# Inverse softmax sums through DRAM: 4-byte pieces become 1 KB rows made by VectorE's transposes

### Which function is being tuned?

```
for block in (0, 1):                       # 32 groups in the first, 8 in the second
    h    = group_norm(x) * gamma + beta     # over a group's channels and all pixels
    q, k, v = Wq h + bq, Wk h + bk, Wv h + bv
    attn = softmax(q^T k * 128**-0.5)       # 1024 x 1024 per image, over the keys
    x    = x + Wo (attn v) + bo
```

### What does the change do?

- `inverses` holds, for each work, 32 rows of 1024 numbers. After the reciprocals VectorE makes `inv_rows` (`inverse_rows`): it reads each column of `inv_sum` 32 times over and transposes in blocks of 32x32. Partition 32 r + j then holds, for each tile t, the inverses of queries 128 t + 32 r to 128 t + 32 r + 31, the same for all 32 values of j.
- `write_inverses` writes `inv_rows`: each partition one piece of 1 KB, into row j at column 256 r. It waits for the new semaphore `inv_rows_ready`.
- `spread_inverses` reads the 32 equal rows four times, one row of 4 KB for each of the 128 partitions.
- In each row the numbers stand in the order (r, t, q) and not (t, r, q). `scaled_output` therefore reads `scale` in runs of 32 elements with strides; the other operands keep their addresses.
- SyncE spreads the inverses before it writes the halves of tile 0, and no longer after.
- The wait for the inverses' last write is moved from the reciprocals to `inverse_rows`. `output`, which adds to the image, is as it was.

```
--- before.py
+++ after.py
@@ -168,12 +168,13 @@
 
         planes = nc.dram_tensor("planes", [MOVED * (STEPS - MOVED_FROM), P, 2, N], U16, kind="Internal").ap()
         halves = [sb(f"halves{i}", [P, 2, N], U16) for i in range(PLANES)]
-        inverses = nc.dram_tensor("inverses", [STEPS, TILES, P], F32, kind="Internal").ap()
+        inverses = nc.dram_tensor("inverses", [STEPS, BLOCK, N], F32, kind="Internal").ap()
         scale = [sb(f"scale{i}", [P, N]) for i in (0, 1)]
         scaled = [sb(f"scaled{i}", [P, HALF]) for i in (0, 1)]
         neg_max = [sb(f"neg_max{i}", [P, TILES]) for i in (0, 1)]
         row_sum = [sb(f"row_sum{i}", [P, TILES]) for i in (0, 1)]
         inv_sum = [sb(f"inv_sum{i}", [P, TILES]) for i in (0, 1)]
+        inv_rows = [sb(f"inv_rows{i}", [P, TILES * BLOCK]) for i in (0, 1)]
 
         bn = sb("bn", [P, 2 * BN])
         mean_var = sb("mean_var", [P, 2])
@@ -221,6 +222,7 @@
         neg_max_ready = sem("neg_max_ready")
         exp_done = sem("exp_done")
         inv_sum_ready = sem("inv_sum_ready")
+        inv_rows_ready = sem("inv_rows_ready")
         inverses_written = [sem(f"inverses_written{i}") for i in (0, 1)]
         scale_loaded = [sem(f"scale_loaded{i}") for i in (0, 1)]
 
@@ -468,6 +470,10 @@
 
             return probs[b % 2][:, 0:MOVED, 2 * quarter * P:(2 * quarter + 2) * P].rearrange("p t (k q) -> p k t q", k=2)
 
+        def by_block(buffer):
+
+            return buffer.rearrange("p (t r q) -> p t r q", r=P // BLOCK, q=BLOCK)
+
         def by_keys(buffer):
 
             return buffer.rearrange("p (k t q) -> p k t q", k=2, t=MOVED)
@@ -522,23 +528,22 @@
 
             def write_inverses(b):
 
-                sp.wait_ge(inv_sum_ready, b + 1)
-                sp.dma_start(inverses[b].rearrange("t p -> p t"), inv_sum[b % 2][:, :],
-                             allow_slow_non_contiguous=True) \
+                sp.wait_ge(inv_rows_ready, b + 1)
+                sp.dma_start(inverses[b].rearrange("j (r c) -> r j c", c=TILES * BLOCK), inv_rows[b % 2][:, :]) \
                     .then_inc(inverses_written[b % 2], 16)
 
             def spread_inverses(b):
+
 
                 sp.wait_ge(inverses_written[b % 2], 16 * (b // 2 + 1))
                 wait(sp, out_scaled, 2 * (b - 1))
-                sp.dma_start(scale[b % 2][:, :],
-                             inverses[b:b + 1].rearrange("b t p -> b (t p)").broadcast_to([P, N])) \
+                sp.dma_start(scale[b % 2][:, :], inverses[b:b + 1].broadcast_to([P // BLOCK, BLOCK, N])) \
                     .then_inc(scale_loaded[b % 2], 16)
 
             for b in range(MOVED_FROM, STEPS):
                 write_inverses(b - 1)
+                spread_inverses(b - 1)
                 write_halves(b, 0)
-                spread_inverses(b - 1)
                 write_halves(b, 1)
                 fetch_transposed(b, 0)
                 write_halves(b, 2)
@@ -1265,9 +1270,16 @@
 
 
                 dve.wait_ge(exp_done, TILES * (b + 1))
-                if b > 1:
-                    dve.wait_ge(inverses_written[b % 2], 16 * (b // 2))
                 dve.reciprocal(inv_sum[b % 2][:, :], row_sum[b % 2][:, :]).then_inc(inv_sum_ready, 1)
+
+            def inverse_rows(b):
+
+
+                dve.wait_ge(inv_sum_ready, b + 1)
+                wait(dve, inverses_written[b % 2], 16 * (b // 2))
+                dve.transpose(inv_rows[b % 2][:, :].rearrange("p (t q) -> p t q", q=BLOCK),
+                              inv_sum[b % 2][:, :].rearrange("p (t q) -> p t q", q=1).broadcast_to([P, TILES, BLOCK])) \
+                    .then_inc(inv_rows_ready, 1)
 
             def low_probs_half(b, quarter, i):
 
@@ -1303,8 +1315,10 @@
                 if half == 0:
                     dve.wait_ge(scale_loaded[b % 2], 16 * (b // 2 + 1))
                 wait(dve, out_done, 2 * (b - 1) + half + 1)
-                part = slice(half * HALF, (half + 1) * HALF)
-                dve.tensor_tensor(scaled[half][:, :], ps_out[:, :], scale[b % 2][:, part], ALU.mult) \
+                tiles = slice(half * TILES // 2, (half + 1) * TILES // 2)
+                dve.tensor_tensor(by_block(scaled[half][:, :]), by_block(ps_out[:, :]),
+                                  scale[b % 2][:, :].rearrange("p (r t q) -> p t r q", r=P // BLOCK, t=TILES)[:, tiles],
+                                  ALU.mult) \
                     .then_inc(out_scaled, 1)
 
             def output(half, b):
@@ -1361,6 +1375,7 @@
                 low_values("v1", 1)
                 maxima(8, 1, 1, 0)
                 reciprocals(0)
+                inverse_rows(0)
                 statistics_of_half(2, two, 1)
                 row_terms("v2", 1)
                 low_values("v2", 1)
@@ -1385,6 +1400,7 @@
                         spread_sums(a + 1)
                     if a > 1 and slot == 0:
                         reciprocals(a - 1)
+                        inverse_rows(a - 1)
                     if a == 1 and slot in (3, 7):
                         scaled_output(slot // 4, 0)
                         output(slot // 4, 0)
```

### What did one profiled run look like?

The page is one execution under the profiler, slowest core; times in us unless marked ns, Lnnn a source line. Parts: engine busy times, 40 slices in busy tenths (PEclk is TensorE's granted clock), DMA queues, the critical chain, the costliest instruction groups (busy, mean ns, idle before and its releaser), DMA issues.

```text
span 370.4 us, 3909 instructions; the slowest of 8 cores (347.9 to 370.4 us)
## 1 busy us (share of the span) xinstructions
PE 272.7 (74%) x1305; PEld 222.9 (60%) x1305; DVE 223.3 (60%) x413; ACT 188.6 (51%) x306; POOL 116.5 (31%) x126
## 2 busy tenths in 40 slices
PE   7999727979579394898099659990799708990485
PEld 7888616857468373686088447870678607780374
DVE  3999217768478372785198438980498506960535
ACT  2497222668633684355376168731786226760431
POOL 4353304236601555017062164510753014400000
PEclk9999965999989799699679959997599966996599
DMA  7200999700998398998799739997379945996241
GB/s 199 87 1 13 28 94 257 120 0 15 94 191 173 42 35 85 252 140 17 26 159 220 78 33 77 213 186 19 38 140 229 118 46 57 219 232 46 16 113 57
DMA packets 76947, 38.56 MB, mean 104 GB/s; under 512 B 67840, under 2 KB 71936, under 8 KB 76928
## 3 DMA queue, kind: packets, MB, share of 16 engines
q1 hardware_dynamic: 76928, 38.32, 71.7%
HBM read 6.82 MB, written 16.81 MB: 64 GB/s over the span
## 4 chain that ended last, share of the span: by engine, by line
DMA 37%; PE 17%; SPq 17%; issue 16%; POOL 6%; DVE 3%; ACT 3%; ACTq 0%; POOLq 0%; DVEq 0%
DMA planes<-halves 19%; SPq L519 15%; DMA probs<-planes 10%; DMA inverses<-inv_sum 6%; DMA scale<-inverses 3%; POOL halves L629 3%; PE ps_out L891 2%; PE ps_out L892 2%; PE ps_out L893 2%; SPq L508 2%; PE ps_scores L864 2%; POOL probs_t_low L636 2%; PE ps_scores L975 2%; PE ps_scores L976 1%; PE ps_scores L978 1%
## 5 line engine op out<-in xcount | busy, mean ns | idle before, releaser
L891 PE MATMUL ps_out<-probs_t_high,v_high 128*128 128x512 f32 x124 | 57.5, 463 | 79.8 <-DVE g_low L1249 38.4
L797 ACT ACTIVATE probs<-ps_scores,neg_max 128x1024 f32<-128x1024 f32 x62 | 69.2, 1116 | 38.7 <-DVE neg_max L1259 36.6
L1259 DVE CUSTOM_DVE_ANT_0 ps_scores<-ps_scores,row_term 128x1024 f32<-128x1024 f32 x62 | 76.1, 1228 | 16.4 <-PE ps_scores L978 13.5
L891 PEld LDWEIGHTS ps_out<-probs_t_high,v_high 128*128 128x128 f32 x124 | 25.7, 208 | 88.9 <-issue 42.9
L629 POOL COPY halves<-probs 128x2048 uint16<-128x2048 uint16 (+1 forms) x35 | 53.6, 1551 | 50.5 <-ACT probs L797 46.6
L774 ACT ACTIVATE probs_t_high<-probs 128x1024 fp32r<-128x1024 f32 x27 | 28.4, 1055 | 67.4 <-DMA probs<-planes 64.2
L764 ACT ACTIVATE probs_t_high<-ps_trans 128x512 fp32r<-128x512 f32 x66 | 36.2, 596 | 41.6 <-PE ps_trans L997 31.5
L975 PE MATMUL ps_scores<-hn_s_high,g_high 128*128 128x512 f32 x122 | 53.7, 440 | 0.0
L893 PE MATMUL ps_out<-probs_t_high,v_low 128*128 128x512 f32 x124 | 53.2, 429 | 0.0
L892 PE MATMUL ps_out<-probs_t_low,v_high 128*128 128x512 f32 x124 | 53.1, 428 | 0.0
L976 PE MATMUL ps_scores<-hn_s_low,g_high 128*128 128x512 f32 x122 | 51.2, 420 | 0.0
(11 more groups left out here) (157 smaller groups left out, 359.5 us busy)
## 6 DMA issues: line engine op xcount, KB each, us to landing
planes<-halves SPq DMA_DIRECT2D x21, 512.0 KB, 8.4
scale<-inverses SPq DMA_DIRECT2D x8, 512.0 KB, 7.0
planes<-halves SPq DMA_DIRECT2D x14, 256.0 KB, 4.5
image<-in_x SPq DMA_DIRECT2D x3, 512.0 KB, 8.3
out<-image SPq DMA_DIRECT2D x3, 512.0 KB, 5.8
probs<-planes SPq DMA_TRANSPOSE x35, 7.5
image<-in_x SPq DMA_DIRECT2D x2, 256.0 KB, 2.8
w_raw<-in_weights SPq DMA_DIRECT2D x4, 128.0 KB, 5.3
```

The lines of the kernel that those rows point to most:

```text
L797: act.activation(probs[parity][:, tile, :], scores_banks(a, tile)[:, :], ACT.Exp, scale=-1.0, bias=neg_max[parity][:, tile:tile + 1], accu ...
L891: pe.matmul(ps, stationary[HIGH], moving[HIGH], start=start, stop=False)
L1259: dve.tensor_tensor_reduce(out=banks[:, :], in0=banks[:, :], in1=row_term[parity][:, tile:tile + 1].broadcast_to([P, N]), scale=-1.0, scal ...
```

### How fast was the old version?

| | |
|---|---|
| median of 3 runs | 374.1 us (372.39 to 375.07) |
| the profiled execution | 372.1 us, span of its slowest core (core 7) 370.4 us |
| spans of the 8 cores | 347.9 to 370.4 us |
| busy share: TensorE, VectorE, ScalarE, GpSimd | 74%, 60%, 51%, 31% |
| mean share of the 16 DMA engines | 71.7%, 38.56 MB in 76947 packets |

### What was expected?

DMA waiting for DRAM, jammed by 1024 4-byte writes, bounds each step's loop. Profiled 372.1 us - 74.2 (six turns) - 9 (opening) - 1 (end) + 0.5 (VectorE) = 288.4, median 290; range 271 to 322 at 80%.

### Did it help?

New time over old: 0.7705, so faster.

The changed kernel takes 287.98 us (median of 4 runs, 285.57 to 288.7) against 374.36 us before: a ratio of 0.7705, 95% interval 0.765 to 0.776. The profiled execution took 285.6 us.

The account below looks back on a forecast made before the run.

Parts of the forecast that it names:

- The jam and its cause: Inverse write: 1024 scattered 4-byte pieces jam DRAM for later transfers; with 1 KB pieces its report takes 3 us, not 19.3.
- Rival A: DRAM jams on all cores' 512 KB halves written together, not the 4-byte pieces; median 346 us, chance 12%.
- The halves' write: SyncE's 512 KB write of halves in each step takes 5.8 us, like other 512 KB stores, in place of 14.7.
- The turn: One step's loop between ScalarE's heads falls from 44.4 to 32 us; six turns save 74.2 us.
- The opening: Work 0's wait for its scale and ScalarE's remote stall shrink: 9 us less, between 5 and 13.
- The end: Last step's scaled output no longer waits for the scale: 1 us less, of 3.75 us idle VectorE.
- The scale's load: Spreading of the inverses, 512 KB, takes 5.8 us and lands about 9 us after the inverse write's issue.
- The order: SyncE's wait before the first halves costs nothing if the report comes within 9 us; earlier spreading relieves each step 2 us.
- VectorE: Eight transposes at 0.45 us each, mostly covered, put 0.5 us on the path; the strided multiply costs nothing extra.
- The clock: TensorE's granted clock is higher after the change, since TensorE stands less; no size given.
- Rival B: SyncE's queue: a still late inverse report holds the first halves; 17 us slower, median 392 us, chance 5%.
- Rival D: Engines bound the steps at 30 us each; median 271 us, the forecast's low end, within its 80%.

Follow-up runs that it names:

- the second and third group: Follow-up sets of four runs each, beside the kernel before at 385.94 and 384.02 us; the unaltered changed kernel took 280.61 and 281.37 us there.

### Why the prediction held, and where it did not

Forecast 290 us, range 271 to 322; measured 288. By its steps:

- **The jam and its cause**: right, and now shown. With the pieces gone reports come after 3.4 us (I took 3); with them put back, after 19.0. Rival A's halves, all written at the same time by all cores, do not jam by themselves.
- **The halves' write**: 5.35 us in step 3, forecast 5.8, but that is luck. I took the price of the stores of `out`; with a quick load of the scale the same halves land in 2.7 us (the run with the rows outermost), and here the slow load still runs beside them and doubles that.
- **The turn**: 30.85 us on core 7, forecast 32, before 44.4. But it is another bound. I made the turn out of the DMA loop, 31.6, and took the engines' 29.1 as a floor just below. The DMA loop got shorter than I priced: from the head at 126.05 to the halves 8.7 us, to the first load 5.35, and from there to the next head, which no longer waits, at most 16.9, where I had 18.5. The engines' floor was 1.8 us too low: the exponentials of tiles 2 to 7, 18.2 us apart in before, are 19.4 apart now (135.69 to 155.09). I had taken them from a step that began with a stall of 8.58 us, in which TensorE could run ahead; that this is the reason is likely and not shown.
- **The opening**: 14.0 us (78.40 against 64.36), forecast 9 and at most 13. ScalarE's stall for something remote went with the jam. **The end**: 2.4 us (25.8 against 23.5), forecast 1.
- **The scale's load**: mis-sized. I gave it 5.8 us; in the opening it takes 9.6 (issued at 35.64, used at 45.30). With the rows outermost it lands after 4.2 to 5.9 us (core 4). The missed cause is its outermost count of 4, which I had in the diff before me. It costs 1.5 to 1.7% of the time.
- **The order**: right that SyncE's new wait costs nothing, for the report is early. I gave it a relief of 2 us a turn; undone, beside the slow load, it costs 3.2%.
- **VectorE**: transpose 0.446 us (0.45), strided multiply 0.685 us, unchanged: right.
- **The clock**: forecast to be higher. On core 7 it is, 0.993 in place of 0.871; on core 3, which sets the time, it is 0.891 in place of 0.887.
- **The sum**: on core 7 it is 14.0 + 81.1 + 2.4 = 97.5 us against 83.7 forecast. On core 3 86.5 us are left. That the number is so close is luck: the fall of the clock took back what came beyond my forecast, most of it in the turns and the opening. Where no core lost clock, the same kernel takes 281 us and not 288.
- **Rival B** was priced at +17 us; in the kernel that tries its order the comparable execution is 1 us longer, the median of both 4. **Rival D** is what bounds the turns now, with 30.85 us and not 30.

### What carries over to other kernels?

Look at when a small DRAM write is reported, not at how long its packets take. A thousand pieces of 4 bytes that lie close together in DRAM hold the later transfers of the core, and by the pattern of the neighbours those of one more (not tried apart); write longer pieces, or lay the small ones apart, 64 bytes being enough here to take most of it away. And give a broadcast load an outermost count that uses all DMA engines: here that, or a single row, is worth 1.5 to 1.7% more than the change as it is. And when VectorE has to read the new layout, look at the stride: runs of 32 elements cost nothing here, single elements 8 apart made the multiply take 70% longer.

### What did the hardware show beyond that?

- 1024 pieces of 4 bytes, out of the DMA engines at once in the kernel before, were worth some 120, 57 or 9 us of kernel, only by how they lay in DRAM. By the rule of the Trainium skill ("DMA: Bandwidth & Descriptors", section Specifications) for transfers below 512 B, pieces of 32 bytes would be read, modified and written too; in the run with 128 of them none of it can be seen in the time.
- In the measurement of the result pairs of neighbouring cores lost clock while TensorE was hardly ever idle. Core 3 in the same stretch of time as core 7 above:

```profile
126.05:156.94 30.89, 30.89 (x140) 26.29 (x139) 25.86 (x47) 22.53 (x36) 16.67 (x16) 0.81 0.66 152
```

TensorE is busy throughout, at a mean granted 0.81 between the levels 1.2 and 2.4 GHz, and its turns take 32.8 us (127.81 to 258.98, four turns). The page of core 3 shows full clock until some 113 us. In the other executions of that measurement one to three of the four pairs fell, to 0.88 or 0.89, not always the same; in the second and third group none did in any execution, and there the same kernel takes 280.6 and 281.4 us. Why these cores, and why in one measurement only, was not tried.
